# An attention edge loop: segment maxima in two copies spread over two items, masks made an item ahead, and the weighing of v split 1:3 between VectorE and ScalarE

**Profile.** One profiled execution on the slowest core, in us unless ns is written; L12 is line 12 of the kernel. 1 busy time (PEld: TensorE's weight loads), 2 busy tenths in 40 slices (PEclk: granted clock), 3 DMA queues, 4 the chain that ended last, 5 costly groups with the idle time before them and its releaser, 6 DMA issues. The chain is left out here.

```text
span 3882.2 us, 52206 instructions
## 1 busy us (share of the span) xinstructions
PE 2880.8 (74%) x11271; PEld 1844.4 (48%) x11271; DVE 2059.0 (53%) x5656; ACT 1377.9 (35%) x3675; POOL 1350.2 (35%) x1290
## 2 busy tenths in 40 slices
PE   3999920567666667799969947676676766799999
PEld 1444410223333333466544436565565655558787
DVE  9997020455555555645544446666666666561123
ACT  1333300022212222378845524445454544331211
POOL 1887777644444443200012243333333332000000
PEclk9999965798888888899989977788888888799999
DMA  4444410333333332144457774344443442136565
GB/s 135 154 154 155 154 37 3 105 109 102 110 99 106 105 103 99 44 122 128 132 157 316 307 251 126 116 136 119 131 134 120 128 125 74 53 126 203 176 206 170
DMA packets 215997, 517.18 MB, mean 133 GB/s; under 512 B 50757, under 2 KB 81895, under 8 KB 212007
## 3 DMA queue, kind: packets, MB, share of 16 engines
q0 software_dynamic: 69936, 221.12, 18.0%
q1 hardware_dynamic: 115058, 222.81, 17.2%
q10 hardware_dynamic: 30724, 70.03, 5.0%
HBM read 333.34 MB, written 180.49 MB: 132 GB/s over the span
## 5 line engine op out<-in xcount | busy, mean ns | idle before, releaser
L1654 POOL DMA_INDIRECT edge_kv<-table,rows_i x391 | 370.7, 948 | 640.4 <-SPq L1630 563.5
L1670 PE MATMUL ps<-acc,x 128*128 x880 | 291.7, 461 | 352.9 <-DVE x L1844 314.3
L695 POOL DMA_INDIRECT rel_g<-table,rows_i x391 | 390.0, 998 | 451.6 <-SPq L707 357.2
L331 POOL DMA_INDIRECT records<-rec,slots x391 | 474.0, 1212 | 201.9 <-issue 124.6
L383 PE MATMUL ps<-w,xt 128*128 128x512 f32 x1000 | 436.4, 596 | 0.6 <-ACT xt L348 0.6
L1173 PE MATMUL ps<-cells_wide,cells_near 128*128 128x448 bf16 x980 | 313.0, 416 | 161.5 <-DVE cells_wide L1271 91.5
L1014 PE MATMUL ps<-rel_g,rel_onehot 128*128 x880 | 302.6, 477 | 129.0 <-issue 83.1
L1670 PEld LDWEIGHTS ps<-acc,x 128*128 128x128 f32 x880 | 175.8, 222 | 387.9 <-issue 369.4
L1207 ACT ACTIVATE q<-ps 128x896 f32<-128x896 f32 x100 | 91.7, 917 | 670.2 <-PE ps L1173 670.2
L1306 PE MATMUL ps<-gcn_parts,gcn_cells 128*128 128x512 f32 x1250 | 305.8, 401 | 12.2 <-DMA gcn_cells<-cells 7.9
L1046 DVE TENSOR_TENSOR acc<-acc,ps 128x256 f32 x220 | 92.7, 421 | 404.5 <-PE ps L1014 403.9
(11 more groups left out here) (395 smaller groups left out, 5090.5 us busy)
## 6 DMA issues: line engine op xcount, KB each, us to landing
gcn_cells<-cells SPq DMA_DIRECT2D x250, 320.0 KB, 3.6
table<-tb SPq DMA_DIRECT2D x125, 512.0 KB, 2.6
conv_cells<-cells SPq DMA_DIRECT2D x125, 320.0 KB, 2.9
cells<-q ACTq DMA_DIRECT2D x75, 448.0 KB, 2.7
edge_dst_bc<-dst_rows ACTq DMA_DIRECT2D x110, 256.0 KB, 3.4
cells<-q ACTq DMA_DIRECT2D x25, 256.0 KB, 2.0
records<-rec,slots POOLq DMA_INDIRECT x391
rel_g<-table,rows_i POOLq DMA_INDIRECT x391, 2.8
```

Of the source, the lines that this page charges most:

```text
L331: pool.indirect_dma_start(out=m.records, out_offset=bass.IndirectOffsetOnAxis(ap=slots[:, j:j + 1], axis=0), in_=rec[:, j, :], in_offset=N ...
L695: pool.indirect_dma_start(out=m.g[:, 2 * slot_of(p) + j, 0:D], out_offset=None, in_=table, in_offset=bass.IndirectOffsetOnAxis(ap=m.rows_i ...
L1654: pool.indirect_dma_start(out=kv[:, p % R, j, :], out_offset=None, in_=m.table8[0:ROWS * RELS8, :], in_offset=bass.IndirectOffsetOnAxis(ap ...
L1670: mm = pe.matmul(bank(m, SPREAD[i % 3], j * D, (j + 1) * D), mask(i)[:, j * P:(j + 1) * P], window(m.acc, regs.win(i) + 1, 0, D), start=Tr ...
```

**Old kernel.**

| what | value |
|---|---|
| median of 3 runs | 3887.95 us (3884.22 to 3890.36) |
| the profiled execution | 3884.0 us, its span 3882.2 us |
| the edge loop in the trace | about 2255 to 3330 us |
| busy over the span | PE 74%, DVE 53%, ACT 35%, POOL 35% |
| PE matmul L1670 (`spread_q`), over the loop | 291.7 us busy, 352.9 us idle before it, 314.3 us of that until the mask of L1844 |
| DVE update L1930 (`maxima`) | 164 ns each, each ended before the next began |

**Computes.**

```python
def _L2_gnn_ref(...):
    k = _typed_matmul(h, k_linears, node_type).reshape(n, N_HEADS, D_K)     # 4 heads of 64
    ...
    q_att = jnp.einsum('nhd,rhde->rnhe', q, relation_att)
    v_msg = jnp.einsum('nhd,rhde->rnhe', v, relation_msg)
    aw_q_edge = q_att[etype, col_idx]
    msg_edge = v_msg[etype, row_idx]
    attn_score = jnp.sum(aw_q_edge * k[row_idx], axis=-1)
    score = attn_score * (relation_pri[etype] / SQRT_DK)
    m = jax.ops.segment_max(score, col_idx, num_segments=n)
    ex = jnp.exp(score - m[col_idx])
    denom = jax.ops.segment_sum(ex, col_idx, num_segments=n)
    alpha = ex / denom[col_idx]
    agg = jax.ops.segment_sum(alpha[..., None] * msg_edge, col_idx, num_segments=n)
    ...
```

**Patch.**

1. `m.mx` has two copies. Batch b updates copy b % 2. It first copies the one window that can be shared with the batch before from the other copy, and so waits for the readers of two batches ago and not of the last one.
2. The copy, the 8 updates and the subtraction that gives `moved` are ten steps, five in each of two iterations, with other VectorE work between them. `candidates` comes one iteration earlier, and the spread of the candidates takes two iterations of four items in place of three of at most three; the one-hots are made one iteration earlier for that.
3. `multiply` is cut in two: the product comes first in the iteration and the reduction after the mask, which is now that of the next item.
4. VectorE weighs v for head 0 (128x128 elements) and ScalarE for heads 1 to 3 (six activations per item in place of four).

```diff
@@ -1554,10 +1554,10 @@
     near_at = {items[0] + 4: b for b, items in enumerate(batches)}
     turn_at = {items[0] + B + 1: b for b, items in enumerate(batches)}
     back_at = {items[0] + B + 3: b for b, items in enumerate(batches)}
-    best_at = {items[0] + B + 4 + k: (b, items[3 * k:3 * k + 3]) for b, items in enumerate(batches) for k in range(3)}
-    found_at = {items[0] + 2 * B - 1: b for b, items in enumerate(batches)}
+    best_at = {items[0] + B + 4 + k: (b, items[4 * k:4 * k + 4]) for b, items in enumerate(batches) for k in range(2)}
+    found_at = {items[0] + 2 * B - 2: b for b, items in enumerate(batches)}
     maxed_at = {items[0] + 2 * B: b for b, items in enumerate(batches)}
-    APART, HOT = 5, 6
+    APART, HOT = 4, 5
     SPREAD_BACK, DIFF, WEIGH, SUM, ADD = 17, 18, 19, 20, 21
     total = ITEMS + ADD + 1

@@ -1583,7 +1583,6 @@
         scores = sb("scores", [P, 4, B, 2 * HEADS])
         diff = sb("diff", [P, 2, 2 * HEADS])
         vx = sb("vx", [P, 3, 2, ACCW])
-        old = sb("old", [P, 2, HEADS])
         moved = sb("moved", [P, 2, HEADS])
         factor = sb("factor", [P, 2, HEADS])
         (arrived, released, blank, spread_ready, q_spread, multiplied, scored, repeated, near_turned, near_copied,
@@ -1723,7 +1722,7 @@
                 for j in (0, 1):
                     o = AT + j * HEADS
                     mm = pe.matmul(bank(m, MIXED[k % 3], o, o + HEADS), mask(k)[:, j * P:(j + 1) * P],
-                                   window(m.mx, late.win(k)), start=True, stop=True)
+                                   window(m.mx[:, k // B % 2, :, :], late.win(k)), start=True, stop=True)
                 mm.then_inc(max_spread, 1)
                 late.load(k + 1)

@@ -1798,7 +1797,7 @@
                 act.wait_ge(exp_ready, k + 1)
                 slot = regs.kv(k)
                 for j in (0, 1):
-                    for h in (2, 3):
+                    for h in (1, 2, 3):
                         rows = kv[:, bass.ds(slot, 1), j, D + h * DK:D + (h + 1) * DK].rearrange("p a d -> p (a d)")
                         ins = nc.scalar.activation(vx[:, k % 3, j, h * DK:(h + 1) * DK], rows, ACT.Copy,
                                                    scale=vx[:, k % 3, j, D + h:D + h + 1])
@@ -1854,6 +1853,8 @@
                                         bank(m, SPREAD[i % 3], 0, 2 * D).rearrange("p (j d) -> p j d", j=2),
                                         ALU.mult).then_inc(multiplied, 1)
                 regs.load(i + 1)
+
+            def reduce(i):
                 dve.wait_ge(multiplied, i + 1)
                 if i >= 4 * B:
                     dve.wait_ge(diff_ready, (i // B - 3) * B)
@@ -1912,30 +1913,36 @@
                 nc.vector.tensor_tensor(best2[:, b % 2, 0:len(items), :], two[:, :, 0, :], two[:, :, 1, :],
                                         ALU.max).then_inc(best_ready, 1)

-            def maxima(b):
-                items = batches[b]
-                dve.wait_ge(best_ready, 2 * b + 2)
-                if b >= 1:
-                    dve.wait_ge(max_spread, items[0])
+            def maxima(i, part):
+                b, turn = divmod(i - (2 * B - 1), B)
+                if turn > 1 or not 0 <= b < len(batches):
+                    return
+                items, step = batches[b], 5 * turn + part
+                here, there = m.mx[:, b % 2, :, :], m.mx[:, (b + 1) % 2, :, :]
+                if step == 0 and b >= 1:
                     dve.wait_ge(maxed, items[0])
-                    first = window(m.mx, wins.win(items[0]))
                     if b >= 2:
-                        dve.wait_ge(shifted, b - 1)
-                    nc.vector.tensor_copy(old[:, b % 2, :], first).then_inc(kept, 1)
-                    dve.wait_ge(kept, b)
-                for k in items:
-                    mx = window(m.mx, wins.win(k))
+                        dve.wait_ge(max_spread, batches[b - 2][-1] + 1)
+                    nc.vector.tensor_copy(window(here, first_window(b)), window(there, first_window(b))).then_inc(kept, 1)
+                if 1 <= step <= len(items):
+                    k = items[step - 1]
+                    mx = window(here, wins.win(k))
+                    if step == 1:
+                        dve.wait_ge(best_ready, 2 * b + 2)
+                        if b >= 1:
+                            dve.wait_ge(kept, b)
                     if k >= 1:
                         dve.wait_ge(maxed, k)
                     nc.vector.tensor_tensor(mx, mx, best2[:, b % 2, k % B, :], ALU.max).then_inc(maxed, 1)
                     wins.load(k + 1)
-                    if k == items[0] and b >= 1:
-                        home = window(m.mx, into_first(b))
-                if b >= 1:
-                    dve.wait_ge(maxed, items[-1] + 1)
-                    if b >= 3:
-                        dve.wait_ge(factored, b - 2)
-                    nc.vector.tensor_tensor(moved[:, b % 2, :], old[:, b % 2, :], home, ALU.subtract).then_inc(shifted, 1)
+                if step == 9:
+                    if b >= 1:
+                        dve.wait_ge(maxed, items[-1] + 1)
+                        if b >= 3:
+                            dve.wait_ge(factored, b - 2)
+                        nc.vector.tensor_tensor(moved[:, b % 2, :], window(there, first_window(b)),
+                                                window(here, first_window(b)), ALU.subtract).then_inc(shifted, 1)
+                    load_open(b + 1)

             opened = [dve.alloc_register(f"edge_open{k}") for k in (0, 1)]

@@ -1943,7 +1950,7 @@
                 if 1 <= b < len(batches):
                     dve.load([opened[b % 2]], m.items[0:1, batches[b][0], I_WIN:I_WIN + 1])

-            def into_first(b):
+            def first_window(b):
                 return dve.snap(opened[b % 2], min_val=0, max_val=NT)

             def differences(k):
@@ -1954,12 +1961,10 @@
                                         ALU.subtract).then_inc(diff_ready, 1)

             def weigh(k):
-                part = kv[:, bass.ds(rows.kv(k), 1), :, D:D + 2 * DK].rearrange("p a j d -> p (a j) d")
+                part = kv[:, bass.ds(rows.kv(k), 1), :, D:D + DK].rearrange("p a j d -> p (a j) d")
                 dve.wait_ge(exp_ready, k + 1)
-                heads = lambda v: v.rearrange("p j (h d) -> p j h d", d=DK)
-                nc.vector.tensor_tensor(heads(vx[:, k % 3, :, 0:2 * DK]), heads(part),
-                                        vx[:, k % 3, :, D:D + 2].rearrange("p j (h o) -> p j h o", o=1)
-                                        .to_broadcast([P, 2, 2, DK]), ALU.mult).then_inc(by_dve, 1)
+                nc.vector.tensor_tensor(vx[:, k % 3, :, 0:DK], part, vx[:, k % 3, :, D:D + 1].to_broadcast([P, 2, DK]),
+                                        ALU.mult).then_inc(by_dve, 1)
                 rows.load(k + 1)

             def add(k):
@@ -1982,9 +1987,10 @@
                 into.load(k + 1)

             load_open(1)
+            masks(0)
             for i in range(total):
-                if i < ITEMS:
-                    masks(i)
+                if 1 <= i <= ITEMS:
+                    multiply(i - 1)
                 if i in repeat_at:
                     repeat(repeat_at[i])
                 if i - 2 in near_at:
@@ -1993,17 +1999,21 @@
                     running(turn_at[i - 1])
                 if i in found_at:
                     candidates(found_at[i])
-                if i in maxed_at:
-                    load_open(maxed_at[i] + 1)
-                    maxima(maxed_at[i])
+                if i + 1 < ITEMS:
+                    masks(i + 1)
+                maxima(i, 0)
+                if 1 <= i <= ITEMS:
+                    reduce(i - 1)
+                maxima(i, 1)
                 if 0 <= i - DIFF < ITEMS:
                     differences(i - DIFF)
+                maxima(i, 2)
                 if 0 <= i - ADD < ITEMS:
                     add(i - ADD)
+                maxima(i, 3)
                 if 0 <= i - WEIGH < ITEMS:
                     weigh(i - WEIGH)
-                if 1 <= i <= ITEMS:
-                    multiply(i - 1)
+                maxima(i, 4)
             for r in opened:
                 dve.free_register(r)
             regs.free()
@@ -2649,7 +2659,7 @@
         m.rstd = sb("rstd", [P, NT])
         m.zero = sb("zero", [P, 1])
         m.dis = sb("dis", [P, NT])
-        m.mx = sb("mx", [P, WINDOWS, HEADS])
+        m.mx = sb("mx", [P, 2, WINDOWS, HEADS])
         m.bias = sb("bias", [P, 3, D])
         m.skip = sb("skip", [P, NTYPES])
```

**After the run.** Faster: a run takes 3.1% less time than it did.

| kernel | time, median | ratio to the kernel before (95% interval) |
|---|---|---|
| before | 3886.22 us | |
| changed | 3766.89 us | 0.9693 (0.968 to 0.9706) |

The change made the kernel 119 us faster, 3.1%. The forecast was 3680 us (3635 to 3745): the direction was right, the gain a little over half of what was expected.

The account below looks back on a forecast made before the run. Hand-overs between engines, none full, were taken to set the edge loop's pace. Savings of 5.6 us and 2 to 3 us bring a batch from 37.9 to 30 us, some 208 us in all: 3680 us (3635 to 3745).

Parts of the forecast that it names:

- the 7.9 us by which the forecast had the batch shrink: Edge loop: a batch of 8 items was to go from 37.9 us to 30 us, 27 times.
- the chain of the maxima: Edge loop, VectorE: ten tiny steps, more wait than work, with the next item's mask and TensorE behind; 7.6 us a batch.
- its 2.80 us wait: Edge loop: VectorE sits until TensorE has read the old maxima; the two copies take these 2.80 us away.
- the first term: Edge loop, maxima: copies remove the wait, spreading leaves only some 2 us of step work; 5.6 us a batch gained.
- the ordinary items: Edge loop, other 30.3 us of a batch: masks ahead, cut multiply and less VectorE weighing save 2 to 3 us.
- ScalarE's 4.3 us more a batch: Edge loop: 16 more activations a batch at 0.27 us each, on top of ScalarE's 17.6 us.
- The floor: Edge loop: with TensorE at 25.2 us and VectorE 23.8 us of work, no engine allows a batch much below 28 us.
- the danger that would turn the whole change around: Edge loop: ScalarE's longer turn adds 1 us on each of 220 items, ending near 3900 us; slower had chance 0.02.

Follow-up runs that it names:

- the maxima alone: The kernel before with only two copies of the maxima, ten steps over two iterations, and candidates, spread_best and one-hots on the new schedule: 3804.56 us, ratio 0.978.

**Why the prediction was right in direction and wrong in size.**

The forecast was 3680 us (3635 to 3745), 8 us less a batch of 8 items; 3766.89 us was measured, ratio 0.9693 (0.968 to 0.9706), 4 us less a batch.

**Main cause of the measured outcome.** TensorE's waits shrank by as much as forecast, but its matmuls got longer. Its idle time fell by 7.8 us a batch, close to the 7.9 us by which the forecast had the batch shrink (in part by luck, as the single terms below were off); its busy time, on the same matmuls, rose by 3.8 us, and the batch came to 33.4 in place of 37.4 us. The table takes the batch from the starts of `moved`, and TensorE's busy time from the 400 us from 2400 on. The last column is the part of that busy time that lies in 1 us windows with a granted clock below 0.75.

| kernel | time | batch | TensorE busy | TensorE idle | busy at the low clock |
|---|---|---|---|---|---|
| before | 3886.22 us | 37.4 us | 25.8 us | 11.6 us | 25% |
| the maxima alone | 3804.56 us | 34.4 us | 27.5 us | 6.9 us | 36% |
| with the masks an item ahead and the cut in multiply as well | 3715.14 us | 31.2 us | 27.1 us | 4.1 us | 39% |
| with ScalarE weighing three heads on top, the whole change | 3766.89 us | 33.4 us | 29.6 us | 3.8 us | 51% |

So two parts of the change brought some 174 us (beside these runs the kernel before took 3889 to 3892 us) and the third gave 52 us back. The gains are the end of standing still: TensorE's idle time ahead of `spread_q`, put down to the mask, went from 124.3 us in the 400 us to 78.6 and then 14.6 us. The loss from the new split is not more waiting of TensorE, whose idle time stayed about the same (4.1 and 3.8 us); its matmuls took 2.4 us a batch more. The mean granted clock of the stretch (0.84, 0.84, 0.82 and 0.77 from the first row to the last) shows less of this than the last column, since it also counts the time in which TensorE waits at the low clock.

**That the chain of the maxima holds all engines up, and its 2.80 us wait goes: right.** One VectorE iteration of 11.25 us with the chain became two of 5.44 us.

**That spreading leaves only the 0.16 us of each of the ten steps, some 2 us: wrong, the first term mis-sized.** Two such iterations take 10.9 us where the shortest ordinary one takes 2.5 us, so the steps still cost up to 5.8 us a batch, nearly 0.6 us each. Counted with the waits of an ordinary iteration that they now cover, the two iterations are 4.1 us shorter than the chain's iteration and an ordinary one were (15.0 to 10.9 us), where the forecast had 5.6 us. Over 27 batches that is some 40 us, an estimate of the same size as the 35 us by which the kernel without the new split missed the 3680 us. Before, they stood 0.53 us apart, 0.37 us of it idle, and I took the idle time for the wait of one step for the last, which other work would fill. It is not: with other work between them, 0.24 to 0.47 us of idle time still stands next to most of the small steps. What VectorE does in that time was not isolated. The iterations take 5.44 us in all kernels with the changed loop's order, with 0.77, 0.82 and 0.89 of granted clock and with either split of v, so the cause lies with VectorE's own sequence and not with TensorE's clock. What was gained is that TensorE and ScalarE go on meanwhile.

**That the ordinary items get 2 to 3 us a batch shorter: wrong as it stood, and right without the split.** Their mean is 3.83 us against 3.82 us before. With two heads for each engine it is 3.47 us, 2.1 us less over six items.

**That ScalarE's 4.3 us more a batch need not be paid for, since no engine has more than 25.2 us of work and so none allows much below 28 us: this is the step that failed most.** ScalarE's own work came out as forecast (17.6 + 4.3 = 21.9 us, and 261.90 of 400 us, over 33.4 us, is 21.9 us). The floor was a sum of busy times, with TensorE's at 25.2 us. But TensorE's busy time is no constant: it rose to 29.6 us, as more of it fell at the low clock. The forecast had named ScalarE's longer turn only as the danger that would turn the whole change around, at 1 us an item; it was there, at 52 us over 220 items, 0.24 us an item.

**How the clock comes in is shown, how the split lowers it only in part.** 32 extra matmuls a batch of 256 columns among the narrow ones of `spread_best` raised the granted clock to 0.89 and took the time from 3766.89 to 3728.43 us, though they are more work; the same 32 with 8 columns left it at 0.76 and the time rose to 3825.27 us. With the clock kept up in that way, undoing the split brought 15 us and no longer 52. So about 37 us of the split's price go through the clock, as far as the extra matmuls do nothing but raise it; whether the other 15 us are real is unclear, as the intervals overlap. The new split was not run without the other parts. What in ScalarE's longer turn brings the clock down was not isolated by a run, but the traces point at one wait. ScalarE copies `topx`, the maxima that `spread_best` spreads, behind its activations, six an item in place of four, and TensorE's idle time for it ahead of the narrow matmuls is 8.1 us of 400 with the new split, 4.5 us with the old. The narrow matmuls are those of `spread_best`, of five columns, which come in two or three groups a batch. Batch by batch, over the 400 us in the five kernels without extra matmuls:

| kernel | batches in which TensorE waited for `topx` ahead of the first narrow group | of these, the clock fell within 4 us | batches without that wait | of these, the clock fell within 4 us |
|---|---|---|---|---|
| before | 0 | | 11 | 0 |
| the maxima alone | 0 | | 11 | 1 |
| two heads for each engine | 7 | 6 | 5 | 0 |
| the whole change | 10 | 10 | 1 | 0 |
| the whole change, `spread_best` in three iterations | 11 | 11 | 0 | |

The waits were 0.29 to 1.69 us. With the 32 wide matmuls the wait was there in 7 of 12 batches and the clock fell behind it in one. So in these rows the clock falls where the short wait and the narrow matmuls come together. That the wait is the cause is not shown: no run brought `topx` earlier with all else the same. That putting `spread_best` into two iterations in place of three would be to blame was tested and fell: with three the kernel took 3781.78 us, the clock was 0.72 in the profiled execution, and the wait was there in every batch, as the last row of the table has it.

The Trainium skill, "TensorE: Matmul & The Clock Gate", Part 1, says that "the default state is throttled, and activity releases the throttle", with two levels. The traces agree on the levels: windows of 2 us show 0.50 or 1.00, and values between only where one holds a change. Its section "Why this matters for your kernels" warns of idle gaps between bursts of matmuls; here the waits ahead of such falls were 0.29 to 1.69 us, and narrow matmuls followed them, so a search for long gaps alone would have missed this one.

**What to carry to other kernels.**

Once the idle time is taken out of a loop, TensorE's busy time is the floor only at the clock that it will then get: look where the clock falls, and what kind of matmuls, narrow or wide, stand ahead of it, before adding up busy times. A wait of half a microsecond ahead of narrow matmuls, which looks free, is worth a look there too: here the falls went with it, though no run showed it to be their cause. Moving work from an engine that seems full to one that seems idle has to be tried apart from the rest: here some 0.13 us an item were saved on VectorE and 0.24 us an item lost. Tiny dependent VectorE operations cost about half a microsecond each in this loop even with other work between them; take some of them away rather than spread them.

**What the runs showed of the hardware that was not expected.**

- Adding matmuls can make a kernel faster: 32 of 256 columns a batch took off 38 us, 32 of 8 columns added 58 us. Where more of the work was at the full clock already (39% at the low one in place of 51%), the same 32 wide ones changed the time by 1 us.
- The clock fell while the profile has TensorE at or near full busy time: 1.72 of 2.00 us busy in the window of the fall and 2.00 of 2.00 in the next at 0.50, behind one with 1.07 of 2.00. The busy share says nothing of columns.
- In the five kernels without extra matmuls the clock fell within 4 us of the first narrow group in 27 of 28 batches in which TensorE had waited 0.29 to 1.69 us for `topx`, and in 1 of 28 in which it had not.
- An update of 128x4 elements has 0.16 us of busy time and made VectorE's iteration 0.5 to 0.6 us longer, whether the one before it had just ended or long ago.
